# Scaling q on GpSimd ahead of its transpose and subtracting the maximum on TensorE, in a fused attention and feed-forward kernel

## The chip, the cores and the metric

The kernel runs on the 8 cores of one Trainium2 chip. The metric is the device time of the slowest core in microseconds (us); the time of a kernel is the median of its runs. Engines are named as in the profile: PE is TensorE (PEld its weight loads), DVE is VectorE, ACT is ScalarE, POOL is GpSimd, SP issues DMAs.

## The reference

Four sequences of 1024 tokens with 128 features. First a causal attention with one head of 128, added to its input and normalised over the features. Then six layers of this form, and at last their result is added to the input of the six and normalised again:

```
# x: (4, 1024, 128); shift: the upper 64 features come from the token before
qkv = shift(x) @ Wqkv[i]                 # 16 heads of 64
q = l2norm(q) * q_scale;  k = l2norm(k) * k_scale
q, k = rotary(q) * scale, rotary(k) / scale
sim = 8 * q @ k.T                        # windows of 32 queries, this window's
sim = where(allowed, sim, -big)          # 32 keys and the 32 before them
x = softmax(sim) @ v @ Wo[i] + x
h = layernorm(shift(x)) * g + b
a, gate = split(h @ W1[i] + b1)          # 2 x 341
x = (a * gelu(gate)) @ W2[i] + b2 + x
```

## The kernel before

Each of the 8 cores takes one half of one sequence: 640 tokens (some are computed twice, so that no core waits for another), which are 5 tiles of 128 tokens. Six layers make 30 tiles, numbered T = 0 to 29 throughout. A tile passes through a pipeline: projection of k and q (six products of 512 columns each in three parts, because the operands are split in a high and a low part), squares on ScalarE, rotation on VectorE (t1 and t2, by a table with the scales in it), sums of squares, a floor, the power -0.5 on GpSimd, addition of the two rotated parts on GpSimd, turns (transposes on TensorE) of q and k, scores, maxima, exponentials, turn of the probabilities p, weighing of v, normalisation (`share`), turn of the output o, and output projection. The feed-forward part works on chunks of tiles, (0,1), (2,3) and (4), with a mean, a variance and a spread on TensorE, and the products `up` and `down`.

In the kernel before, k is scaled with its norm by VectorE (`scale_k`) ahead of its turn. q is not: it is turned raw, and its norm `rn` comes in as the `scale` of the exponential, with `nb` = -max * norm as its `bias`. Both differ from head to head, so ScalarE runs one exponential per head, 16 a tile, each 128x64:

```
for n in range(HALF * j, HALF * (j + 1)):
    e = nc.scalar.activation(prob[:, n * DH:(n + 1) * DH], banks(4, 2)[:, n * DH:(n + 1) * DH], ACT.Exp,
                             bias=nb[:, T % 2, n:n + 1], scale=rn[:, T % 2, 0, n:n + 1])
```

Each engine has a list of pieces written out by hand, which it runs in that order once per step s: `at_tile(s - 2, scores, 0)` is the first half of the scores of tile s - 2, `at_chunk(s, mean)` the mean of the chunk whose step is s (chunks have the steps 5l+4, 5l+6 and 5l+8 of layer l), and `at_weights` rounds or splits a piece of the next layer's weights. The numbers in different engines' lists are offset against each other and only semaphores bind them. An engine never goes past a piece that waits. Tile 0 or 2 or 4 of the next layer can be fetched (`fetch`: xs_hi on ScalarE, then xs_lo on VectorE by L1016 and L1017) only when `add_y` (L1176) has written x of the chunk before.

PSUM's 8 banks are shared: q in 0 and 1, k in 2 and 3, scores and weighed values in 4 and 5, all turns and v in turn in 6 and 7. Bank 4 also holds mean, variance and spread; banks 2, 3 and 0 `up`, bank 2 `down`, bank 1 the output projection.

Lines of the profile: L598 turns, L619 to L621 projections, L655 and L659 scores, L671 weighing, L680 output projection, L694 variance, L725 down, L845 and L850 squares, L894 exponentials, L1036 and L1040 rotations, L1092 maxima (`top`), L1100 `bias`, L1122 `share`, L1086 `scale_k`, L472 and L477 powers of q and k, L481 and L485 additions of k and q, L339 splits of weights, L1145 `add_eps`.

## Time and profile before

| | |
|---|---|
| time, median of 3 runs | 683.07 us |
| lowest and highest | 682.84 and 687.04 us |
| span of the profiled execution, slowest core (6) | 680.5 us |
| spans of the 8 cores | 678.2 to 680.5 us |
| median minus that span | 2.6 us |
| mean granted clock of TensorE, core 6 | 0.957 of full |

The span runs from the first to the last instruction of a core; for the profiled execution no time other than this span stands in the records, so it is set beside the median of the runs. Busy shares tell how much of the span an engine worked, and the timeline and the waits tell which engine was late at a given place. A layer takes some 100 us, and layers repeat closely from one to the next.

### The profile page before, as it was taken

How to read it: one execution, taken by the hardware profiler on the slowest of the kernel's cores; microseconds unless marked ns; L12 is line 12 of the kernel's file. 1: busy time of each engine (PE TensorE's matmuls, PEld its weight loads, DVE VectorE, ACT ScalarE, POOL GpSimd, SP SyncE). 2: the span in 40 equal slices, each digit the busy share in tenths (PEclk: the TensorE clock that was granted, in tenths of full speed). 3: DMA queues.
4: the chain of work that ended last, by engine and by line, in shares of the span. 5: the costliest groups of instructions: out<-in, count | busy, mean ns of one | idle time of the engine just before them, and what ended most of it. 6: DMA issues, size and time to landing. Idle time of an engine off the chain costs nothing.

```text
span 680.5 us, 18068 instructions; the slowest of 8 cores (678.2 to 680.5 us)
## 1 busy us (share of the span) xinstructions
PE 573.6 (84%) x6585; PEld 463.4 (68%) x6615; DVE 562.1 (83%) x932; ACT 521.1 (77%) x1115; POOL 421.2 (62%) x204
## 2 busy tenths in 40 slices
PE   5776788989889979889789888899888889889784
PEld 2554667767677757677667677777677777677673
DVE  0867788989988989998989898988898988989443
ACT  3534878979879979889979789979788879788731
POOL 7637676676676675766665776766675765656201
PEclk9987799989989999999999999999899999999975
DMA  8222323253432242433243333253323222222200
GB/s 222 77 78 67 97 73 87 63 106 79 114 94 66 60 112 73 114 95 73 67 111 87 95 87 75 79 113 98 81 74 75 63 56 71 59 59 53 63 1 19
DMA packets 34592, 55.10 MB, mean 81 GB/s; under 512 B 9806, under 2 KB 14156, under 8 KB 34508
## 3 DMA queue, kind: packets, MB, share of 16 engines
q1 hardware_dynamic: 31258, 50.45, 29.6%
q10 hardware_dynamic: 3250, 3.52, 1.8%
q8 instruction: 54, 0.88, 0.6%
q14 instruction: 30, 0.25, 0.1%
HBM read 22.14 MB, written 0.33 MB: 33 GB/s over the span
## 4 chain that ended last, share of the span: by engine, by line
PE 41%; DVE 29%; issue 14%; POOL 7%; ACT 2%; DVEq 1%; POOLq 0%; ACTq 0%
PE ps L598 9%; PE ps L671 8%; DVE t L1040 6%; PE ps L619 4%; POOL rn L472 4%; DVE t L1036 4%; DVE mx L1092 4%; PE ps L621 4%; PE ps L620 4%; DVE nb L1100 3%; DVE ss L1068 3%; PE ps L680 3%; DVE gl L1169 3%; POOL sqc L490 2%; PE ps L725 2%
## 5 line engine op out<-in xcount | busy, mean ns | idle before, releaser
L894 ACT ACTIVATE prob<-ps,nb,rn 128x64 f32<-128x64 f32 x480 | 149.5, 430 | 24.1 <-DVE nb L1100 23.4
L472 POOL TENSOR_TENSOR rn<-ss,half 128x16 f32<-128x16 f32 x30 | 87.3, 2909 | 87.5 <-DVE ss L1077 87.4
L477 POOL TENSOR_TENSOR rn<-ss,half 128x16 f32<-128x16 f32 x30 | 87.2, 2906 | 21.3 <-DVE ss L1081 21.3
L485 POOL TENSOR_TENSOR t<-t 128x1024 f32<-128x1024 f32 x30 | 71.2, 2373 | 31.6 <-DVE t L1040 31.5
L598 PE MATMUL ps<-ident,t 128*128 128x128 f32 x480 | 72.9, 280 | 18.6 <-ACT vsb L874 15.6
L481 POOL TENSOR_TENSOR t<-t 128x1024 f32<-128x1024 f32 x30 | 74.0, 2466 | 23.2 <-DVE t L1040 23.2
L1036 DVE TENSOR_TENSOR t<-ps,rot 128x1024 f32<-128x1024 f32 x60 | 73.2, 1219 | 17.0 <-ACT sq L845 10.6
L598 PEld LDWEIGHTS ps<-ident,t 128*128 128x128 f32 x480 | 55.1, 142 | 38.7 <-issue 28.8
L1040 DVE TENSOR_TENSOR t<-ps,rot 128x512 f32<-128x512 f32 x120 | 76.7, 680 | 0.0
L868 ACT COPY kpad<-ps 64x512 f32<-64x512 f32 x120 | 69.2, 577 | 2.6 <-PE ps L598 1.1
L659 PE MATMUL ps<-kpad,qT 128*32 128x128 f32 x1920 | 66.6, 281 | 4.4
L619 PE MATMUL ps<-wqk_lo,xs_hi 128*128 128x512 f32 x120 | 57.6, 480 | 6.0 <-DVE xs_lo L1017 6.0
L659 PEld LDWEIGHTS ps<-kpad,qT 128*32 128x32 f32 x1920 | 50.0, 111 | 18.2 <-issue 18.1
L680 PEld LDWEIGHTS ps<-oT,wo 128*128 128x128 f32 x480 | 59.7, 196 | 2.8 <-issue 0.2
L671 PE MATMUL ps<-vbd,pT 128*32 128x128 f32 x1920 | 60.1, 278 | 0.3 <-DVE ysh L1159 0.3
L680 PE MATMUL ps<-oT,wo 128*128 128x128 f32 x480 | 60.1, 280 | 0.0
L671 PEld LDWEIGHTS ps<-vbd,pT 128*32 128x32 f32 x1920 | 52.1, 112 | 11.1 <-issue 11.1
L1100 DVE SCALAR_TENSOR_TENSOR nb<-mx,rn 128x8 f32<-128x8 f32 x60 | 53.8, 896 | 5.9
L828 ACT COPY pT<-ps 128x512 f32<-128x512 f32 x60 | 34.5, 600 | 29.7 <-PE ps L598 29.5
L598 PE MATMUL ps<-ident,on 128*128 128x128 f32 x240 | 39.3, 288 | 18.6 <-DVE on L1122 18.6
L828 ACT COPY oT<-ps 128x512 f32<-128x512 f32 x60 | 35.1, 585 | 20.0 <-PE ps L598 19.4
L621 PE MATMUL ps<-wqk_hi,xs_hi 128*128 128x512 f32 x120 | 50.2, 418 | 0.0
(130 smaller groups left out, 1422.1 us busy)
## 6 DMA issues: line engine op xcount, KB each, us to landing
vbd<-vsb SPq DMA_DIRECT2D x480, 64.0 KB, 2.0
raw<-in_wqkv SPq DMA_DIRECT2D x18, 512.0 KB, 4.0
rot<-in_rot SPq DMA_DIRECT2D x6, 640.0 KB, 4.8
wo<-in_wo ACTq DMA_DIRECT2D x5, 512.0 KB, 4.2
raw<-in_w SPq DMA_DIRECT2D x6, 341.0 KB, 3.3
qk_sc<-in_qk_sc SPq DMA_DIRECT2D x6, 128.0 KB, 6.1
w<-in_w ACTq DMA_DIRECT2D x5, 128.0 KB
t<-in_xT SPq DMA_DIRECT2D x1, 512.0 KB, 3.6
```

Of the source, the lines that this page charges most:

```text
L472: nc.gpsimd.tensor_tensor(rn[:, T % 2, 1, :], ss[:, T % 2, 1, :], half[:, :], ALU.pow).then_inc(k_norm, 1)
L477: nc.gpsimd.tensor_tensor(rn[:, T % 2, 0, :], ss[:, T % 2, 0, :], half[:, :], ALU.pow).then_inc(q_norm, 1)
L598: mm = nc.tensor.transpose(ps[:, bank, m * P:(m + 1) * P], src[:, o:o + P], ident[:, :])
L619: nc.tensor.matmul(ps[:, bank, :], xs_hi[:, T % 2, :], lo, start=True, stop=False)
L621: return nc.tensor.matmul(ps[:, bank, :], xs_hi[:, T % 2, :], hi, start=False, stop=True)
L659: mm = nc.tensor.matmul(ps[w * WIN:(w + 1) * WIN, 4 + j, (m % 4) * P:(m % 4 + 1) * P], qT[:, T % 2, m, w * WIN:(w + 1) * WIN], kpad[:, m, ...
L671: mm = nc.tensor.matmul(ps[w * WIN:(w + 1) * WIN, 4 + m // 4, (m % 4) * P:(m % 4 + 1) * P], pT[:, m, w * WIN:(w + 1) * WIN], vbd[:, T % 2, ...
L680: mm = nc.tensor.matmul(ps[:, 1, 0:P], wo[:, m, :], oT[:, m, :], start=(m == 0), stop=(m == PAIRS - 1))
L894: e = nc.scalar.activation(prob[:, n * DH:(n + 1) * DH], banks(4, 2)[:, n * DH:(n + 1) * DH], ACT.Exp, bias=nb[:, T % 2, n:n + 1], scale=r ...
L1036: nc.vector.tensor_tensor(by_head(t1[:, g, :]), src, cos, ALU.mult).then_inc(done, 1)
L1040: nc.vector.tensor_tensor(by_head(t2[:, g, :])[:, :, e:e + DH // 2], src[:, :, DH // 2 - e:DH - e], sin, ALU.mult).then_inc(done, 1)
L1100: nc.vector.scalar_tensor_tensor(out=nb[:, T % 2, heads], in0=mx[:, T % 2, heads], scalar=-1.0, in1=rn[:, T % 2, 0, heads], op0=ALU.mult, ...
```

## The change

q is multiplied by its norm on GpSimd (`scale_q`), behind the addition and both powers and ahead of its turn. The scores then need no factor. The maximum is written negated, in the type float32r, by the reduction itself (`top`), and TensorE adds it to the scores in PSUM with a product of the identity and the 8 negated maxima, each repeated over its 64 columns (`lower`). One exponential of 128x512 then serves 8 heads, two a tile. `bias` and its tensors go. The norms stay powers on GpSimd. All five lists are reordered, in position and in offset; the rest of the first attention (`rest_of_first`) runs at step -3 on each engine, ahead of all pieces of tiles.

```diff
-        mx = sb("mx", [P, 2, HEADS])
-        nb = sb("nb", [P, 2, HEADS])
+        identr = sb("identr", [P, P], F32R)
+        nmax = sb("nmax", [P, 2, HEADS], F32R)
...
-        STEPS = range(-3, ALL + 9)
+        STEPS = range(-3, ALL + 26)
...
                 def norm_q(T):
                     pool.wait_ge(q_low, T + 1)
-                    after(pool, exp_done, 2 * (T - 1))
+                    after(pool, q_ready, T - 1)
...
+                def scale_q(T):
+                    pool.wait_ge(q_added, T + 1)
+                    pool.wait_ge(q_norm, T + 1)
+                    nc.gpsimd.tensor_tensor(by_head(t1[:, 0, :]), by_head(t1[:, 0, :]), per_head(rn[:, T % 2, 0, :]), ALU.mult).then_inc(q_ready, 1)
...
+                    at_chunk(s - 13, deviation)
+                    at_weights(s - 15, split_weights, W1_PIECE)
+                    at_chunk(s - 22, last_deviation)
+                    at_weights(s - 13, split_weights, Q_PIECE)
+                    at_weights(s - 13, split_weights, V_PIECE)
...
+                    at_tile(s - 13, add_k)
+                    at_tile(s - 13, add_q)
+                    at_tile(s - 13, norm_k)
+                    at_tile(s - 13, norm_q)
+                    at_tile(s - 13, scale_q)
+                    at_weights(s - 13, split_weights, K_PIECE)
+                    at_chunk(s - 12, squares)
...
                 def turn_q(T, j):
-                    pe.wait_ge(q_added, T + 1)
+                    pe.wait_ge(q_ready, T + 1)
...
+                def lower(T, j):
+
+                    if T == 0:
+                        pe.wait_ge(identr_ready, 1)
+                    pe.wait_ge(top_ready[j], T + 1)
+                    top = nmax[:, T % 2, HALF * j:HALF * (j + 1)]
+                    nc.tensor.matmul(ps[:, 4 + j, :], identr[:, :], per_head(top, HALF), start=False, stop=True,
+                                     skip_group_check=True).then_inc(lowered, 1)
...
+                    at_chunk(s - 4, up, 1)
+                    at_tile(s - 5, scores, 0)
+                    at_tile(s - 6, turn_o, 0)
+                    at_tile(s - 6, turn_o, 1)
+                    at_tile(s - 5, scores, 1)
+                    at_tile(s - 5, lower, 0)
+                    at_chunk(s - 4, up, 2)
+                    at_tile(s - 6, outputs)
+                    at_chunk(s - 4, down)
+                    at_tile(s - 5, lower, 1)
+                    if s == -3:
                         rest_of_first()
...
+                    at_tile(s - 4, values, 0)
+                    at_chunk(s - 3, mean)
+                    at_tile(s - 4, values, 1)
+                    at_tile(s - 5, turn_p, 0)
+                    at_tile(s - 3, project_k)
+                    at_tile(s - 5, turn_p, 1)
+                    at_tile(s - 3, project_q, 0)
+                    at_tile(s - 4, turn_q, 0)
+                    at_chunk(s - 3, variance)
+                    at_tile(s - 4, turn_k, 0)
+                    at_tile(s - 4, turn_k, 1)
+                    at_chunk(s - 5, last_turn)
+                    at_tile(s - 3, project_q, 1)
+                    at_chunk(s - 3, spread)
+                    at_tile(s - 4, turn_q, 1)
+                    at_tile(s - 5, weigh)
+                    at_chunk(s - 3, up, 0)
...
+                nc.scalar.copy(identr[:, :], ident[:, :]).then_inc(identr_ready, 1)
...
-                    act.wait_ge(nb_ready[j], T + 1)
+                    act.wait_ge(lowered, 2 * T + j + 1)
                     act.wait_ge(s1_pv, TILES)
-                    for n in range(HALF * j, HALF * (j + 1)):
-                        e = nc.scalar.activation(prob[:, n * DH:(n + 1) * DH], banks(4, 2)[:, n * DH:(n + 1) * DH], ACT.Exp,
-                                                 bias=nb[:, T % 2, n:n + 1], scale=rn[:, T % 2, 0, n:n + 1])
-                    e.then_inc(exp_done, 1)
+                    nc.scalar.activation(prob[:, j * 512:(j + 1) * 512], ps[:, 4 + j, :], ACT.Exp).then_inc(exp_done, 1)
...
+                    at_tile(s - 7, fetch_one_of, 2)
+                    at_tile(s - 8, copy_v, 0)
+                    at_tile(s - 9, copy_p, 0)
+                    at_weights(s - 7, round_weights, V_PIECE)
+                    at_tile(s - 7, square_k)
...
+                    at_tile(s - 8, exps, 0)
+                    at_tile(s - 6, fetch_one_of, 4)
...
+                    at_tile(s - 8, exps, 1)
+                    at_chunk(s - 7, next_ff)
+                    at_tile(s - 6, fetch_one_of, 0)
...
-                    after(dve, nb_ready[h], T - 1)
-                    nc.vector.tensor_reduce(mx[:, T % 2, HALF * h:HALF * (h + 1)], by_head(ps[:, 4 + h, :]), AX.X, ALU.max).then_inc(mx_ready[h], 1)
-
-                def bias(T, h):
...
+                    nc.vector.tensor_reduce(nmax[:, T % 2, HALF * h:HALF * (h + 1)], by_head(ps[:, 4 + h, :]), AX.X, ALU.max,
+                                            negate=True).then_inc(top_ready[h], 1)
...
+                    at_tile(s, fetch_one_of, 4)
+                    at_tile(s - 1, scale_k)
+                    at_chunk(s, centre)
+                    at_tile(s, fetch_one_of, 2)
+                    at_tile(s, fetch_one_of, 0)
+                    at_tile(s - 1, copy_v, 1)
+                    at_tile(s - 2, total)
+                    at_chunk(s, add_eps)
+                    at_tile(s - 2, inverse)
+                    at_tile(s + 2, next_rot)
+                    at_chunk(s, diagonal)
+                    at_tile(s, rotate_k0)
+                    at_chunk(s, normed)
+                    at_tile(s, rotate_k1)
+                    at_chunk(s, low_part)
+                    at_chunk(s - 4, last_normed)
+                    at_tile(s, rotate_q0)
+                    at_tile(s - 2, share)
+                    at_tile(s, rotate_q1)
+                    at_chunk(s - 2, last_sum)
+                    at_tile(s, sum_k)
+                    if s == -3:
                         rest_of_first()
...
+                    at_tile(s - 1, top, 0)
+                    at_tile(s, floor_k)
+                    at_tile(s, sum_q)
+                    at_tile(s + 1, fetch_one_of, 1)
+                    at_chunk(s, hidden, 0)
+                    at_chunk(s, hidden, 1)
+                    at_chunk(s, hidden, 2)
+                    at_tile(s - 1, top, 1)
+                    at_tile(s - 2, add_x)
+                    at_tile(s, floor_q)
+                    at_chunk(s + 1, shift)
+                    at_tile(s + 1, fetch_one_of, 3)
+                    at_chunk(s, add_y)
```

## Rows read from the trace of the kernel before

**Rows 1.** The page, busy time of the engines:

```profile
PE 573.6 (84%) x6585; PEld 463.4 (68%) x6615; DVE 562.1 (83%) x932; ACT 521.1 (77%) x1115; POOL 421.2 (62%) x204
```

**Rows 2.** Waits of all engines: who, for whom, us in total, times, longest:

```profile
ACT prob L894 <- DVE nb L1100: 23.4, 13, 4.0
...
PE ps L725 <- DVE gl L1169: 21.9, 17, 1.8
...
PE ps L598 <- DVE on L1122: 18.6, 13, 2.3
```

**Rows 3.** TensorE's timeline, 313 to 414 us: start, length, instructions, [idle before]:

```profile
313.77 0.60 PE L598 MATMUL ps<-ident,t 128*128 128x128 f32 x4
...
325.67 1.53 PE L725 MATMUL ps<-gl,w 128*128 128x256 f32 x6 [1.27 <-DVE gl L1169]
...
333.71 1.03 PE L598 MATMUL ps<-ident,t 128*128 128x128 f32 x8
...
354.10 0.60 PE L598 MATMUL ps<-ident,t 128*128 128x128 f32 x4
...
374.03 1.03 PE L598 MATMUL ps<-ident,t 128*128 128x128 f32 x8
...
379.16 0.66 PE L598 MATMUL ps<-ident,on 128*128 128x128 f32 x4 [0.93 <-DVE on L1122]
...
387.19 0.63 PE L598 MATMUL ps<-ident,t 128*128 128x128 f32 x4 [0.95 <-ACT vsb L874]
...
392.06 0.60 PE L598 MATMUL ps<-ident,t 128*128 128x128 f32 x4
...
413.50 0.60 PE L598 MATMUL ps<-ident,t 128*128 128x128 f32 x4
```

**Rows 4.** Groups by form, whole span: busy us, mean ns of one, idle before:

```profile
L1100 DVE SCALAR_TENSOR_TENSOR nb<-mx,rn 128x8 f32<-128x8 f32 x60 | 53.8, 896 | 5.9
...
L1086 DVE TENSOR_TENSOR t<-t,rn 128x1024 f32<-128x1024 f32 x30 | 42.8, 1426 | 4.7 <-POOL rn L472 4.4
...
L894 ACT ACTIVATE prob<-ps,nb,rn 128x64 f32<-128x64 f32 x480 | 149.5, 430 | 24.1 <-DVE nb L1100 23.4
...
L778 ACT ACTIVATE t<-ps,nm 128x512 f32<-128x512 f32 x1 | 0.7, 688 | 0.1
...
L619 PE MATMUL ps<-wqk_lo,xs_hi 128*128 128x512 f32 x120 | 57.6, 480 | 6.0 <-DVE xs_lo L1017 6.0
...
L472 POOL TENSOR_TENSOR rn<-ss,half 128x16 f32<-128x16 f32 x30 | 87.3, 2909 | 87.5 <-DVE ss L1077 87.4
...
L485 POOL TENSOR_TENSOR t<-t 128x1024 f32<-128x1024 f32 x30 | 71.2, 2373 | 31.6 <-DVE t L1040 31.5
```

**Rows 5.** Timeline of VectorE and GpSimd, 300 to 332 us:

```profile
301.04 2.36 POOL L485 TENSOR_TENSOR t<-t 128x1024 f32<-128x1024 f32 x1 [1.30 <-DVE t L1040]
301.69 1.73 DVE L1100 SCALAR_TENSOR_TENSOR nb<-mx,rn 128x8 f32<-128x8 f32 x1
...
306.11 0.15 DVE L1100 SCALAR_TENSOR_TENSOR nb<-mx,rn 128x8 f32<-128x8 f32 x1
...
306.42 2.91 POOL L472 TENSOR_TENSOR rn<-ss,half 128x16 f32<-128x16 f32 x1 [3.02 <-DVE ss L1077]
...
308.70 0.28 DVE L1016 TENSOR_TENSOR xs_lo<-xT,xs_hi 64x128 fp32r<-64x128 f32 x1
...
330.84 1.66 POOL L339 TENSOR_TENSOR w_lo<-raw,w_hi 128x682 fp32r<-128x682 f32 x1
331.28 2.30 DVE L1086 TENSOR_TENSOR t<-t,rn 128x1024 f32<-128x1024 f32 x1
```

**Rows 6.** VectorE's timeline, both halves of a layer:

```profile
312.78 0.16 DVE L1145 TENSOR_SCALAR var<-ps 128x2 f32<-128x2 f32 x1 [1.17 <-PE ps L694]
...
320.63 1.28 DVE L1040 TENSOR_TENSOR t<-ps,rot 128x512 f32<-128x512 f32 x2
...
380.15 1.28 DVE L1040 TENSOR_TENSOR t<-ps,rot 128x512 f32<-128x512 f32 x2
```

More of the change, by code:

```diff
@@ L168, in build @@
         k_parts, q_parts, k_added, q_added = (sem(n) for n in ("k_parts", "q_parts", "k_added", "q_added"))
-        k_ready = sem("k_ready")
+        k_ready, q_ready = sem("k_ready"), sem("q_ready")
         turned = {n: sem(f"{n}_turned") for n in "qkpov"}
         copied = {n: sem(f"{n}_copied") for n in "qkpo"}
-        nb_ready = [sem(f"nb_ready{i}") for i in range(2)]
-        mx_ready = [sem(f"mx_ready{i}") for i in range(2)]
+        top_ready = [sem(f"top_ready{i}") for i in range(2)]
         v_copied = [sem(f"v_copied{i}") for i in range(2)]
         v_moved, k_carried = sem("v_moved"), sem("k_carried")
-        s_done, exp_done = (sem(n) for n in ("s_done", "exp_done"))
+        s_done, lowered, exp_done = (sem(n) for n in ("s_done", "lowered", "exp_done"))
+        identr_ready = sem("identr_ready")
         den_ready, rden_ready, pv_done, on_ready = (sem(n) for n in ("den_ready", "rden_ready", "pv_done", "on_ready"))
@@ L752, in _ @@
-                    at_chunk(s - 1, up, 2)
-                    at_tile(s - 2, scores, 1)
-                    at_chunk(s - 1, down)
-                    at_tile(s - 1, values, 0)
-                    at_tile(s - 3, outputs)
-                    at_tile(s - 1, values, 1)
-                    at_tile(s - 1, turn_q, 0)
-                    at_chunk(s, mean)
-                    at_tile(s, project_k)
-                    at_tile(s - 2, turn_p, 0)
-                    at_chunk(s, variance)
-                    at_tile(s - 2, turn_p, 1)
@@ L764, in _ @@
-                    at_tile(s, project_q, 0)
-                    at_tile(s - 1, turn_k, 0)
-                    at_chunk(s, spread)
-                    at_tile(s - 1, turn_k, 1)
+                    at_chunk(s - 4, up, 1)
[5 more added lines that the diff above has]
+                    at_chunk(s - 4, up, 2)
@@ L929, in _ @@
-                    at_tile(s + 2, copy_k, 0)
-                    at_chunk(s + 3, gain)
-                    at_weights(s + 3, round_weights, V_PIECE)
-                    at_tile(s + 3, square_q)
+                    at_tile(s - 7, fetch_one_of, 2)
[3 more added lines that the diff above has]
+                    at_tile(s - 7, square_k)
+                    at_tile(s - 9, copy_p, 1)
@@ new lines, in _ @@
+                    at_tile(s - 8, copy_q, 0)
+                    at_tile(s - 8, copy_k, 0)
+                    at_tile(s - 7, square_q)
+                    at_tile(s - 6, fetch_one_of, 1)
+                    at_chunk(s - 7, gain)
+                    at_tile(s - 8, copy_q, 1)
+                    at_tile(s - 8, copy_k, 1)
+                    at_tile(s - 7, carry_k)
+                    at_tile(s - 6, fetch_one_of, 3)
+                    at_chunk(s - 7, gates, 0)
+                    at_tile(s - 9, copy_o, 0)
@@ L933, in _ @@
+                    at_weights(s - 6, round_weights, K_PIECE)
+                    at_tile(s - 9, copy_o, 1)
+                    at_chunk(s - 7, gates, 1)
+                    at_chunk(s - 7, gates, 2)
+                    at_weights(s - 7, round_weights, W1_PIECE)
+                    at_tile(s - 8, exps, 0)
+                    at_tile(s - 6, fetch_one_of, 4)
+                    at_weights(s - 6, round_weights, Q_PIECE)
+                    at_tile(s - 9, next_wo)
                     if s == -3:
```

91 lines of the change are left out of this document (1 added, 90 removed).

## The prediction, made before the change was run

> **What bounds the kernel now.** I read the busy times first [rows 1]: TensorE 84%, VectorE 83%, ScalarE 77%, GpSimd 62%. No engine is full, so the time is set by waits that go round between them. The table of waits names those that can matter [rows 2]: TensorE waits 21.9 us for the gated products of the feed-forward part ahead of its second layer, 18.6 us for the normalised attention output, and ScalarE waits 23.4 us for the bias of the exponentials. Then TensorE's timeline over one layer [rows 3]. I cut it at the moment when the first projection of q is through and the next turn starts. These cuts lie at 313.77, 333.71, 354.10, 374.03, 392.06 and 413.50, so five windows of 19.94, 20.39, 19.93, 18.03 and 21.44 us make a layer of 99.7 us, and six such layers nearly the whole span. A window with a chunk of feed-forward (the first, third and fifth, tiles 4, 1 and 3 of a layer) differs from a light one (second and fourth, tiles 0 and 2). In the first window TensorE idles once, 1.27 us, so 18.67 us is its work: this window is nearly TensorE's own. In the fourth it idles 0.93 + 0.95 us of 18.03, so its work is at most 16.15: light windows have slack.
>
> **What the lock costs.** The bias on VectorE is 8 numbers a partition, yet it takes 896 ns on average, 53.8 us in all [rows 4]. The timeline tells why [rows 5]: at 301.69 it takes 1.73 us and ends with GpSimd's addition of q (301.04 + 2.36 = 303.40); at 306.11, with nothing on GpSimd, it takes 0.15 us. The scaling of k shows the same: 2.30 us at 331.28 beside a subtraction on GpSimd, 1.43 us on average. So a VectorE instruction with both inputs in SBUF waits until GpSimd's running tensor instruction is over. A power on GpSimd is no such thing: the low part at 308.70 took 0.28 us in the middle of the power from 306.42 to 309.33.
>
> **The change part by part.**
> VectorE loses 60 biases, 53.8 us, 1.8 us a tile; nothing takes their place, since the maximum is only negated as it is written (bounds: 0 to 0.1 us each; I take 0). The addition of q now runs beside reductions, which read one input.
> ScalarE loses 16 exponentials a tile, 149.5 / 30 = 5.0 us, and gets two of 128x512, 0.69 us each by the one such row [rows 4]: 3.6 us a tile off. It was not the bound; the gain is that probabilities, and with them the maxima's banks, are ready earlier.
> TensorE gets two products of 128x512 a tile. The nearest row is 480 ns with its fill, the spacing behind it about half [rows 4]; bounds 0.1 and 0.48, I take 0.3, so 0.6 us a window, or 18 us (6 to 29) over 30 tiles where TensorE is the bound. In light windows it lies in slack. The first waits for a maximum whose reduction now stands behind the rotation of q and the sum of k on VectorE: about 0.3 us of wait in a chunk window. The turn of p, the second projection and all behind them queue behind that wait.
> GpSimd gets one multiplication of 128x1024 a tile. The addition of the same size takes 2.37 us and is the nearest row; a subtraction of 682 elements takes 1.66, the same 2.4 ns an element [rows 5], and the dearest instruction on GpSimd is the power at 2.9. Bounds 2.3 and 2.9, I take 2.4. More than its cost, its place counts: q is turned only after it. GpSimd's list per tile is now add k, add q, power k, power q, scale q, so from the end of q's rotation to the start of the turn lie 2.4 + 2.9 + 2.9 + 2.4 + 0.1 = 10.7 us [rows 4]. Before, only the addition lay there.
> The order: the down product now stands behind the output projection, which covers the gated products: 1.27 us a chunk window back. The turn of the output stands behind weighing and half the scores: the 0.93 us back. Variance stands behind the first turn of q, and spread behind the second projection of q: these are steps of a chain to the statistics' diagonal (from 312.78 some 1.4 us, an estimate, with GpSimd's small power in its middle [rows 6]) which VectorE waits in ahead of rotating k. Under it TensorE has two turns of k and one projection, so TensorE does not wait, but VectorE's rotation of q ends later. Weighing waits for the same spread bank, 0.4 us. DMAs: moves of v, loads of weights and their splits keep their tile; the earlier split of k's and q's weights puts 2.4 us each ahead of add k, inside slack up to 0.9 us.
>
> **Windows after, from these.** Light window: q's rotation ended at 380.15 + 1.28 = 381.43, 7.4 us into the window [rows 6]; the same order of producers holds, say 7.2. 7.2 + 10.7 = 17.9 us, more than TensorE's 16.15 + 0.6. Tile 0 has the rounding of v's weights ahead of the square of k on ScalarE (estimate: twice the elements of the 0.69 us row, so 1 to 1.4 us, half of it in slack; I take 0.6): 18.5. Tile 2 has two weight splits and the scaling of the rotary table: 18.8. Chunk window: 18.67 + 0.5 (variance was just ahead of the cut before; estimate from four short products, 0.60 at 313.77) + 0.6 + waits 0.5 = 20.3. The fifth: half-size chunk, TensorE some 18.8, but q's rotation ends at about 8.9 (before, in the first window, 320.63 + 1.28 - 313.77 = 8.1 [rows 6], plus the later spread), 8.9 + 10.7 = 19.6. Sum: 20.3 + 18.5 + 20.3 + 18.8 + 19.6 = 97.5 us a layer, 2.2 less; six layers 13 us. Start: the rest of the first attention now comes ahead of tile 0 on every list, tile 1's projection waits for the same work either way: 0. End: powers and scale in series (+5.3) against shorter exponentials and no bias (3.6 + 1.8): 0. The profiled execution spans 680.5 us, 2.6 under the median of 683.1; 683.1 - 13 = **670 us**.
>
> **Rivals.**
> A, the lock strikes in the hand-over to the next layer, slower. After a chunk window (tiles 4 and 1) the next projection needs x: down product, addition of x (the down product began 325.67 - 313.77 = 11.9 us into the window; less the wait of 1.27, plus the first turn of q 0.4, variance 0.5, weighing's wait 0.4, first lowering with its wait 0.6, output projection 1.7, it is 14.2; the product 1.2 and the addition with its start 0.5 make 15.9), then on VectorE scaling of k, 1.2 us where nothing blocks it, until 17.1, then the two low parts of xs, 0.3 us each, until 17.75. Scaling of q on GpSimd starts at the rotation's end plus addition and two powers, 9.3 + 2.4 + 2.9 + 2.9 = 17.5 to 17.6. If a low part starts after that, it waits to the end of scale q at 19.95, and the projection starts, the rest of a low part included, up to 2.65 us later. It decides at a few tenths of a us, finer than I can sum. For it: rows 5 show such waits, and the two starts nearly coincide. Against: the low parts come first by my sum. Both chunks in five layers: 10 x 2.65 = 26.5, 683.1 - 13 + 26.5 = 697 us. One of the two: 683.
> The Trainium skill (SBUF — State Buffer, Who interferes with whom) states that a VectorE instruction with two SBUF inputs blocks against any GpSimd instruction that reads SBUF. By that rule the powers would hold the pair too; here the low part of 0.28 us in the midst of a power disagrees.
> A2, powers hold the pair as well when scale q follows at once: scaling of k (15.9) waits until 17.55, low parts end at 19.3, scale q moves to 21.7, window 22.0: 1.7 x 10 = 17, 687 us. The row at 308.70 speaks against it.
> B, GpSimd's chain rules more than I sum: were q's rotation or the chain later by 0.75 us (scale q 2.8 rather than 2.4, rotation 0.35 later), three windows grow by 0.75: 2.2 us a layer, and the gain is gone, 683 us.
> C, TensorE bound and better fed: products at 0.1 us, no waits in chunk windows: 19.3 + 17.9 + 19.3 + 17.9 + 19.0 = 93.4, or 38 us less: 645 us.
>
> **How the numbers follow.** The forecast (655 to 677) 0.46; A in both chunks 0.25, in one 0.11; A2 0.03; B 0.10; C 0.05. A measurement of this kernel can tell about 1% from no change, 676 to 690 us. Faster: forecast and C, 0.51. Same: B, A in one and A2, most of it: 0.22. Slower: A and a rest of A2: 0.27. The likeliest case alone runs from 655 to 677; the range for 8 in 10 leaves out C and the far end of A: 655 to 699 us.
>
> **What would show it.** Right: no bias rows, VectorE near 508 us busy, ScalarE near 410, GpSimd near 492; light windows end in a wait of the turn of q for GpSimd, 1 to 2 us; TensorE's wait for gated products gone. Scale q at 2.4 us. Rival A: low-part rows (L1016 and L1017 now) above 2 us, and TensorE waiting for xs_lo ahead of the projection. A2: the scaling of k at some 3 us. B: waits for q's turn in chunk windows too. What would make me wrong beyond these: a low part of the normalised chunk that loses the pair to add k, which starts 0.1 us after it; that costs 2.1 us a chunk window, and works like A.

## The result: 1.4% slower, not 2% faster

| | before | after | after / before, 95% interval |
|---|---|---|---|
| time, median of 4 runs each | 684.64 us | 694.0 us | 1.014 [1.0104, 1.0176] |
| lowest and highest | 682.84, 687.04 | 691.51, 694.67 | |
| span of the profiled execution | 680.5 us | 691.9 us (core 1) | |

Forecast were 670 us and a range of 655 to 699. The time lies in the range and on its far side: 24 us above the forecast. Two of the four runs of the kernel before took 686 and 687 us; in the later sets of runs its medians are 682.9 to 683.4 us, and every ratio below is taken within its own set. The page of the kernel after, busy time of the engines, beside [rows 1]:

```profile
PE 593.0 (86%) x6675; PEld 473.6 (68%) x6675; DVE 528.0 (76%) x872; ACT 418.2 (60%) x696; POOL 475.2 (69%) x234
```

ScalarE lost 103 us of work (forecast 111) and VectorE 34 (forecast 54), and the time rose all the same. The groups by form of the kernel after, beside [rows 4]:

```profile
L490 POOL TENSOR_TENSOR t<-t,rn 128x1024 f32<-128x1024 f32 x30 | 58.1, 1938 | 4.3
...
L911 ACT ACTIVATE prob<-ps 128x512 f32<-128x512 f32 x60 | 35.8, 597 | 42.8 <-PE ps L676 41.9
...
L676 PE MATMUL ps<-nmax,identr 128*128 128x512 f32 x60 | 29.9, 499 | 3.8 <-DVE nmax L1106 3.8
...
L1092 DVE TENSOR_SCALAR ss<-ss 128x16 f32<-128x16 f32 x30 | 25.5, 850 | 0.0
```

Scaling q took 1.94 us, less than the 2.4 I took. TensorE's timeline of the kernel after, cut like [rows 3] where the first projection of q is through and the next turn starts (here the first turn of q):

```profile
301.39 0.66 PE L604 MATMUL ps<-ident,t 128*128 128x128 f32 x4 [0.67 <-POOL t L490]
...
318.86 0.63 PE L604 MATMUL ps<-ident,prob 128*128 128x128 f32 x4 [0.96 <-ACT vsb L892]
...
321.86 0.60 PE L604 MATMUL ps<-ident,t 128*128 128x128 f32 x4
...
326.29 1.95 PE L686 MATMUL ps<-vbd,pT 128*32 128x128 f32 x64 [0.80 <-DMA vbd<-vsb]
...
340.09 0.63 PE L604 MATMUL ps<-ident,prob 128*128 128x128 f32 x4 [0.63 <-ACT vsb L892]
...
343.09 0.60 PE L604 MATMUL ps<-ident,t 128*128 128x128 f32 x4
...
350.08 0.39 PE L661 MATMUL ps<-maskw,identb 128*128 128x512 bf16 x1 [1.48 <-DVE on L1128]
...
361.99 0.66 PE L604 MATMUL ps<-ident,t 128*128 128x128 f32 x4
...
383.11 1.34 PE L604 MATMUL ps<-ident,t 128*128 128x128 f32 x8
384.81 0.63 PE L604 MATMUL ps<-ident,t 128*128 128x128 f32 x4 [0.36 <-ACT qT L846]
...
390.39 0.39 PE L661 MATMUL ps<-maskw,identb 128*128 128x512 bf16 x1 [1.92 <-DVE on L1128]
390.71 1.80 PE L665 MATMUL ps<-kpad,qT 128*32 128x128 f32 x32
392.43 1.97 PE L604 MATMUL ps<-ident,on 128*128 128x128 f32 x8
...
403.35 0.66 PE L604 MATMUL ps<-ident,t 128*128 128x128 f32 x4 [0.48 <-POOL t L490]
```

| window, us | tile 4 | tile 0 | tile 1 | tile 2 | tile 3 | layer |
|---|---|---|---|---|---|---|
| before | 19.94 | 20.39 | 19.93 | 18.03 | 21.44 | 99.7 |
| forecast | 20.3 | 18.5 | 20.3 | 18.8 | 19.6 | 97.5 |
| after | 21.23 | 18.90 | 21.12 | 20.24 | 20.47 | 102.0 |
| before, mean of 5 layers | 19.94 | 20.45 | 19.92 | 18.59 | 21.20 | 100.1 |
| after, mean of 5 layers | 21.01 | 18.78 | 21.14 | 19.58 | 20.51 | 101.0 |

The first and the third row are one layer, the one that the prediction read, and this layer misleads. Tile 2's window is long where the granted clock falls in it: 19.54, 17.94, 18.03, 19.52 and 17.94 us in five layers of the kernel before, 20.13, 18.79, 20.24, 20.17 and 18.56 in the kernel after; the clock fell in each one above 19.5. Over these five layers on all 8 cores that is 16 of 40 such windows before and 19 of 40 after, so the change hardly altered it, but the layer read had the full clock before and the low one after. By the means a layer is 0.9 us worse, and not 2.2.

Nor do the layers hold all of it. TensorE's timeline at tile 0's first projection, the first cut and the last, kernel before:

```profile
35.35 0.79 PE L619 MATMUL ps<-wqk_lo,xs_hi 128*128 128x512 f32 x1 [5.44 <-DVE xs_lo L1017]
...
76.64 1.04 PE L598 MATMUL ps<-ident,t 128*128 128x128 f32 x8
...
632.45 1.12 PE L598 MATMUL ps<-ident,t 128*128 128x128 f32 x8 [0.37 <-ACT pT L828]
```

and kernel after:

```profile
44.05 0.76 PE L625 MATMUL ps<-wqk_lo,xs_hi 128*128 128x512 f32 x1
...
82.56 1.99 PE L604 MATMUL ps<-ident,t 128*128 128x128 f32 x12
...
644.79 1.09 PE L604 MATMUL ps<-ident,t 128*128 128x128 f32 x8 [1.00 <-POOL t L490]
```

With the rest of the first attention ahead of all tiles, tile 0's first projection starts 8.7 us later and the first cut lies 5.9 us later. The 28 windows between the first and the last cut take 6.4 us more (562.2 against 555.8), what follows 0.9 less (47.1 against 48.0): together the 11.4 us by which the spans differ. On every core the first cut is later (75.9 to 77.8 us before, 80.1 to 83.2 after).

In the chunk windows (tiles 4 and 1) the wait for the gated products is gone as forecast, but TensorE's idle time is the same as before, 1.56 and 1.27 us against 1.41: it now waits at the weighing (0.80) and at the turn of the probabilities (0.63). In light windows TensorE waits at the first scores for the `share` (1.48 and 1.92 us), because scores and weighed values use the same banks, and since the reordering nothing stands between the two.

Tile 2's window shows the loop through GpSimd, one of two ways on which a light window hangs. Its timeline on VectorE and GpSimd, kernel after:

```profile
382.22 3.47 DVE L345 TENSOR_TENSOR rot<-rot,qk_sc 128x1280 f32<-128x1280 f32 x1
385.65 1.23 DVE L1051 TENSOR_TENSOR t<-ps,rot 128x1024 f32<-128x1024 f32 x1
...
390.25 1.28 DVE L1055 TENSOR_TENSOR t<-ps,rot 128x512 f32<-128x512 f32 x2
...
391.60 2.35 POOL L485 TENSOR_TENSOR t<-t 128x1024 f32<-128x1024 f32 x1 [1.09 <-DVE t L1055]
...
394.07 2.90 POOL L472 TENSOR_TENSOR rn<-ss,half 128x16 f32<-128x16 f32 x1
398.34 2.91 POOL L477 TENSOR_TENSOR rn<-ss,half 128x16 f32<-128x16 f32 x1 [1.37 <-DVE ss L1096]
401.39 1.90 POOL L490 TENSOR_TENSOR t<-t,rn 128x1024 f32<-128x1024 f32 x1
```

Turn of q and k (383.11), rotation of the next k into the same buffer t1 (385.65), rotation of q (to 391.5), addition, power, a wait of 1.37 us for q's floor on VectorE, power, scaling, and at 403.35 the next turn of q. Each tile has to go round once, and the turn of k, which frees t1, stands behind the turn of q, which waits for the scaling. The other way leaves GpSimd out: turn of k, rotations, `share`, the scores that wait for it, and TensorE's list from there to the next turn of k. The first experiments below tell the two apart.

Last the place of rival A, the timeline of VectorE and GpSimd at the hand-over to the next layer, kernel after:

```profile
339.42 0.28 DVE L1031 TENSOR_TENSOR xs_lo<-xT,xs_hi 64x128 fp32r<-64x128 f32 x1
339.73 0.29 DVE L1032 TENSOR_TENSOR xs_lo<-xT,xs_hi 64x128 fp32r<-64x128 f32 x1
...
340.08 1.91 POOL L490 TENSOR_TENSOR t<-t,rn 128x1024 f32<-128x1024 f32 x1
```

The low parts end at 340.02, the scaling starts at 340.08. Rival A did not happen.

### The profile page after: what moved, and what is told of

It reads as the page before. It is cut to its first block, busy times and chain, and to the rows that moved or that the text cites. A ratio compares the mean times of both kernels' runs of the same rounds, so it can differ in the third digit from the quotient of the medians.

```text
span 691.9 us, 17685 instructions; the slowest of 8 cores (687.4 to 691.9 us)
## 1 busy us (share of the span) xinstructions
PE 593.0 (86%) x6675; PEld 473.6 (68%) x6675; DVE 528.0 (76%) x872; ACT 418.2 (60%) x696; POOL 475.2 (69%) x234
## 4 chain that ended last, share of the span: by engine, by line
PE 43%; issue 15%; DVE 15%; POOL 10%; ACT 7%; SPq 6%; DMA 4%; ACTq 1%; DVEq 0%; POOLq 0%
PE ps L604 9%; PE ps L665 7%; PE ps L686 7%; SPq L407 6%; PE ps L695 6%; DVE on L1128 4%; DMA vbd<-vsb 3%; POOL rn L477 3%; DVE t L1051 3%; PE ps L661 2%; POOL t L490 2%; PE ps L676 2%; POOL rn L472 1%; ACT wqk_hi L332 1%; PE ps L740 1%
## 5 line engine op out<-in xcount | busy, mean ns | idle before, releaser
L1051 DVE TENSOR_TENSOR t<-ps,rot 128x1024 f32<-128x1024 f32 x60 | 73.1, 1219 | 36.8 <-PE ps L604 32.1
L846 ACT COPY oT<-ps 128x512 f32<-128x512 f32 x60 | 32.9, 588 | 55.6 <-PE ps L604 55.6
L911 ACT ACTIVATE prob<-ps 128x512 f32<-128x512 f32 x60 | 35.8, 597 | 42.8 <-PE ps L676 41.9
L490 POOL TENSOR_TENSOR t<-t,rn 128x1024 f32<-128x1024 f32 x30 | 58.1, 1938 | 4.3
L695 PEld LDWEIGHTS ps<-oT,wo 128*128 128x128 f32 x480 | 56.7, 192 | 3.1 <-issue 2.9
L626 PE MATMUL ps<-wqk_hi,xs_lo 128*128 128x512 f32 x120 | 48.9, 408 | 0.0
```

Source lines behind the costliest of these rows:

```text
L490: nc.gpsimd.tensor_tensor(by_head(t1[:, 0, :]), by_head(t1[:, 0, :]), per_head(rn[:, T % 2, 0, :]), ALU.mult).then_inc(q_ready, 1)
L695: mm = nc.tensor.matmul(ps[:, 1, 0:P], wo[:, m, :], oT[:, m, :], start=(m == 0), stop=(m == PAIRS - 1))
L1051: nc.vector.tensor_tensor(by_head(t1[:, g, :]), src, cos, ALU.mult).then_inc(done, 1)
```

## The experiments

Windows are given in the order tile 4, 0, 1, 2, 3, measured as above in the same layer. Edits with the sign `#` behind them are told in words.

**One half of the change alone.** The lists without the arithmetic, and the arithmetic in the old lists with the least moves that keep every producer ahead of its consumer:

```diff
+ bias(0), bias(1) behind top(0), top(1); 16 exponentials; no scale_q, no lower   # lists only
+ old lists; norm_q, scale_q behind norm_k; turn_q(0) behind turn_k(1);
+ lower(0) behind scores(1), lower(1) behind outputs                              # arithmetic only
```

> The new lists with the old arithmetic: q turned unscaled, biases back behind each maximum, 16 exponentials a tile, no product that lowers. Theory L (loop): what made the changed kernel slow is the loop of one tile: turn of q, turn of k, rotation of the next k (which overwrites what the turn of k reads), rotation of q, addition, two powers, scaling of q, turn of q. Without the scaling the turn of q needs only the addition, the loop is open, and the time falls to 675 to 686. Theory O (order): the reordered lists cost by themselves (statistics behind the turn of q, weighing behind the statistics), and the arithmetic gains; then this kernel is the slowest of all, 700 or more.

> The new arithmetic in the old lists, with the fewest moves that it needs: floor and power of q directly behind those of k and the scaling behind them, the first turn of q behind the turns of k, the two lowerings behind the second scores and the output projection. Here k is turned ahead of q, so the rotation of the next k does not wait for the scaling. Theory L: the loop does not hold k, so the gain of shorter exponentials and no biases comes out: 665 to 680. Theory O: also faster than before, by the same arithmetic, 665 to 680; a third theory A (arithmetic), by which powers and scaling in series cost more than they save wherever they stand, gives 690 or more.

Measured: 787.38 us, 1.1519 [1.1495, 1.1544], and 775.75 us, 1.1344 [1.1317, 1.1371]. So the first is the slowest of all, as theory O said, and the second above 690, as theory A said; theory L missed both. A row of the table of waits (us in total, times, longest) of the first:

```profile
PE ps L598 <- ACT vsb L874: 77.7, 29, 10.0
```

and of the second:

```profile
PE ps L709 <- POOL sqc L495: 50.9, 18, 4.0
```

In the new lists the long exponentials (2.53 us for 8) stand ahead of the copy of v, and TensorE waits up to 4.4 us a window for it. In the old lists the squares of the centred chunk stand behind the whole series on GpSimd, and the variance waits 2 to 4 us for them. The first cut lies at 87.0 us in the first and at 76.2 in the second, beside 82.6 after and 76.6 before: the later start belongs to the new lists and not to the arithmetic. The halves alone cost 104 and 92 us; their costs do not add to the change's 9, so the parts can't be priced this way. They are priced by leaving them out of the whole.

**Scaling and lowering left out.** No `scale_q` (the turn waits for the addition; the scores lack q's norm); no `lower` (the exponentials wait for the maximum; it is not subtracted); neither:

```diff
-                    at_tile(s - 13, scale_q)
...
-                    at_tile(s - 5, lower, 0)
-                    at_tile(s - 5, lower, 1)
```

> The changed kernel without the scaling of q (left out: q stays unscaled, the scores are wrong by the norms); q is turned after its addition, everything else stands. Theory L: the turn of q no longer waits for two powers and the scaling, some 5 to 8 us earlier; 672 to 682. Theory T: the turn of q waits for GpSimd only 7.4 us in all now, TensorE has no idle time elsewhere that this opens: 687 to 694.

> The changed kernel without the products that subtract the maximum (left out; the exponentials wait for the maximum itself). Theory T: 60 products at a spacing of 0.31 us and the wait for the maximum come off TensorE where it is the bound: 14 to 22 us, 672 to 680. Theory L: GpSimd's chain stays as it is, light windows stay at 18.9: 685 to 692.

> The changed kernel without the scaling of q and without both lowering products (the scores are then neither scaled by q's norm nor lowered by their maximum, and the exponential takes them times 0.001 to stay finite; its instruction is otherwise the same). Theory W: a window with a chunk is TensorE's own work plus its waits, a light one is the loop from one turn of q to the next. The two savings then add: 694.0 - 10.0 - 6.7 = 677 us, windows of 20.6 and 20.3 (chunks), 18.2 and 17.5 (light), 20.0 (fifth). Rival S: both removed pieces were covered by the same slack, or what stood behind them comes due; then the time stays at 681 to 684, as with one of them out. If it is above 684, the lists themselves are worse than the old ones even with nothing added to GpSimd and TensorE.

Measured: 684.02 us, 1.0013 [1.0001, 1.0025]; 687.33 us, 1.0058 [1.0039, 1.0077]; 677.23 us, 0.9917 [0.9895, 0.9938]. Against the 694.0 of the change, from another set of runs, scaling costs 10.0 us, lowering 6.7, both 16.8: they add, as theory W said. Taken by the ratios, each within its set, they are 8.7, 5.6 and 15.2 us. Between the first and the last cut (median of the cores, 561.2 us with both) it is 547.0, 554.3 and 538.8, so 14.2, 6.9 and 22.4 us less, of which a start later by another 1 to 3 us takes a part back. Without either, the new lists, short exponentials and no biases, are 0.8% faster than the kernel before, though these kernels leave out what the result needs: 16.6 us less between the cuts, 7.8 more ahead of them. Windows without scaling: 21.21, 18.60, 20.89, 17.98, 20.30. Tile 0's loses 0.3, tile 2's 2.3, of which 1.4 goes with the clock: it fell in none of the 40 windows of tile 2 without scaling. With the full clock in both, one layer earlier, it is 17.67 against 18.79, 1.1 us. So in tile 0's window the way over the `share` binds almost as hard as the one through GpSimd, and in tile 2's, with two weight splits ahead of the addition of k, the one through GpSimd is longer. TensorE's timeline without scaling, the ends of that window (it no longer waits at the turn):

```profile
378.48 1.34 PE L603 MATMUL ps<-ident,t 128*128 128x128 f32 x8
...
385.77 0.39 PE L660 MATMUL ps<-maskw,identb 128*128 128x512 bf16 x1 [1.92 <-DVE on L1127]
...
396.46 0.60 PE L603 MATMUL ps<-ident,t 128*128 128x128 f32 x4
```

Without lowering tile 4's and tile 1's windows lose 0.6 us each (20.64, 20.47). Light ones don't shrink where the clock is the same: tile 2's is 19.08, 18.79 in the kernel after; tile 0's 18.77 and 18.76 in the layers beside. In the layer shown tile 0's is 22.53, on this core alone (18.9 to 19.1 on the others): ScalarE's copy of v waited 3.5 us for a move of v by DMA, and TensorE 2.1 us for the copy. That is lowering's term as forecast: 0.6 where TensorE is the bound, nothing in light windows.

**The loop opened at one place each.** Both turns of k, with their copies, ahead of the first turn of q; both floors right behind q's sum; two buffers for the rotated k (for its room the normalised chunk is kept in the place of the centred one, two small buffers share a place and the mask is kept once); q scaled on VectorE:

```diff
+ turn_k(0), turn_k(1), turn_q(0), variance; copy_k(0), copy_k(1), copy_q(0)   # k first
+ sum_q, floor_k, floor_q                                                      # floors
+ t1k = [t1[:, 1, :], sb("t1k", [P, INNER])[:, :]];  xn = xc                   # two k
+ copy_v(1), scale_q on VectorE; variance ahead of turn_q(0)                   # q on VectorE
```

> The changed kernel with one move: both turns of k (and their copies on ScalarE) ahead of the first turn of q. Theory L: the rotation of the next k starts 1 to 2 us earlier in each window, light windows go from 18.9 to about 17.9 us, the layer from 102 to 97 or 98, the time to 668 to 678. Theory O: the time stays within 690 to 696, since statistics stay behind the turn of q. Theory A: 688 to 694, since the series of powers and scaling is as long as before.

> The changed kernel with both floors directly behind the sum of squares of q on VectorE. The floor of k then no longer stands under the addition of q on GpSimd (0.84 us of which it waited some 0.65), and the floor of q no longer behind the second maximum and the addition of x. Theory L: the power of q starts 0.2 to 1.4 us earlier, in all windows where the loop binds: 10.5 us of GpSimd's waits in all, of which 4 to 10 come off, 684 to 690. Theory O and A: 692 to 695.

> The changed kernel with two buffers for the rotated k, taken in turn by tile, so that the rotation of the next k does not wait for the turns of k (room comes from sharing two small buffers and from a mask that keeps one head's 64 columns and repeats them). Theory L, the loop over GpSimd alone: its 32 us of waits on VectorE go, the light windows fall to 17.9 us and the time to 675 to 683. Theory T (TensorE's own way): what binds is TensorE's work with the product that lowers, and the banks that weighed values and scores share: weighing waits for the normalised chunk, the scores for the normalised output; the two ways end within 0.3 us of each other, so opening one gives little: 688 to 694.

> The changed kernel with the scaling of q on VectorE (behind its half of the copy of v, 1.2 us instead of 1.9) and the variance ahead of the first turn of q. VectorE idles there, waiting for the variance 1.7 to 2.4 us in each window with a chunk. Both theories: the statistics come 0.5 to 1 us earlier, weighing waits less, light windows lose up to 0.8 us of the loop: 680 to 688. If the statistics are not on the way to the end, 692 to 695.

Measured: 720.07 us, 1.0536 [1.0517, 1.0554]; 695.6 us, 1.0174 [1.0158, 1.019]; 713.43 us, 1.0453 [1.0427, 1.0479]; 699.28 us, 1.0241 [1.0225, 1.0258]. None is faster than the change, and only with the floors is it the same within the intervals. With k first the four copies of k stand in a row on ScalarE, the variance comes later, and the chunk windows grow to 23; tile 2's fall to 17.9 where they were 18.79 with the same clock, which the loop explains, tile 0's stay at 18.8. With the floors early GpSimd no longer waits for q's, and tile 2's window is 19.33 us, but tile 0's grow by 0.3, and tile 2's of the layer before has 19.45 against 18.79, there with the low clock. Two buffers are worst in one window a layer, tile 3's, of 24.91 us. The timeline of VectorE, GpSimd and TensorE there:

```profile
309.73 1.28 DVE L1056 TENSOR_TENSOR t<-ps,rot 128x512 f32<-128x512 f32 x2
...
311.27 2.32 DVE L1171 TENSOR_TENSOR xn_lo<-xc,xn_hi 128x128 fp32r<-128x128 f32 x1 [0.26 <-ACT xc L922]
...
311.09 2.35 POOL L482 TENSOR_TENSOR t1k<-t1k,t 128x1024 f32<-128x1024 f32 x1 [3.04 <-DVE t L1056]
...
313.65 0.33 PE L730 MATMUL ps<-xn_hi,w_lo 128*128 128x128 f32 x1 [1.62 <-DVE xn_lo L1171]
...
316.45 1.94 PE L666 MATMUL ps<-kpad,qT 128*32 128x128 f32 x32
```

The low part of the normalised chunk, 128 columns, came 0.18 us behind the start of add k and took 2.32 us. This is the mishap that the prediction named last. TensorE waited 1.62 us for it, and then its granted clock was 0.54 from 314.6 to 322.0: the scores took 1.94 us, not 1.08. Scaling on VectorE puts 1.2 us ahead of the share; TensorE waits 2.7 us for it in tile 2's window, and again the scores behind take 1.94.

**One piece moved at each of the new waits.** The copy of v ahead of the casts of x; weighing ahead of the second turn of q; `normed` ahead of rotating k:

```diff
+ ScalarE: copy_v(0), fetch_one_of 2, fetch_one_of 0
+ TensorE: spread, weigh, turn_q(1), up(0)
+ VectorE: diagonal, normed, rotate_k0
```

> One move on ScalarE: the first copy of v stands ahead of the casts of x for the next tiles 2 and 0. Theory W: the turn of the probabilities starts 0.6 us earlier in each chunk window (waits for vsb of 0.63, 0.63 and 0.96 us a layer), at most 2.2 x 6 = 13 us off, 681 us. Rival A of the prediction, the lock: the low parts of x now end at 340.02 and the scaling of q on GpSimd starts at 340.08. Moved 0.6 us later they fall into its 1.9 us, and the projection's second product waits for them: two windows a layer get 1.3 us longer instead (1.9 less the 0.6), 694 + 10 x 1.3 = 707 us, with low-part rows near 2 us. If neither, 688 to 697.

> One move on TensorE: weighing stands ahead of the second turn of q. Theory B4 (the banks): in light windows the first scores wait for the share of the weighed values (1.5 and 1.9 us); with the turn of q (0.45 us) in between, the wait is 0.45 shorter, and the clock falls less often after it: -0.9 to -1.5 a layer, 685 to 689 us; chunk windows keep their length, because the weighing there waits anyway. Rival L (the loop): light windows end when the scaling of q is through, and the shorter wait comes back as a longer one at the turn of q; 692 to 695.

> One move on VectorE: normed (x minus mean times the spread) stands ahead of the first rotation of k. Theory W: the weighing waits for it (0.51, 0.80 and 0.51 us a layer, though the trace names the moves of v); these go, 1.8 x 6 = 11 us at most; VectorE waits some 0.9 us more ahead of rotating k, so squares, rotation of q and scaling of q end later by that, which light windows do not see (they hold no chunk) and chunk windows have slack for: 684 to 688. Rival: q's rotation is what ends the chunk windows, or the wait is for the moves of v as the trace says: 694, or above it by up to 0.9 x 18 = 16 us.

Measured: 719.44 us, 1.0524 [1.0498, 1.0549]; 738.59 us, 1.0806 [1.0787, 1.0825]; 708.95 us, 1.0395 [1.0366, 1.0423]. The first made the prediction's rival A come true. Its timeline of VectorE, GpSimd and TensorE at the hand-over:

```profile
351.15 0.28 DVE L1031 TENSOR_TENSOR xs_lo<-xT,xs_hi 64x128 fp32r<-64x128 f32 x1 [0.48 <-ACT xs_hi L837]
351.47 1.88 DVE L1032 TENSOR_TENSOR xs_lo<-xT,xs_hi 64x128 fp32r<-64x128 f32 x1
...
351.26 1.94 POOL L490 TENSOR_TENSOR t<-t,rn 128x1024 f32<-128x1024 f32 x1
...
353.40 0.79 PE L625 MATMUL ps<-wqk_lo,xs_hi 128*128 128x512 f32 x1 [2.02 <-DVE xs_lo L1032]
354.00 0.63 PE L626 MATMUL ps<-wqk_hi,xs_lo 128*128 128x512 f32 x1
```

The second low part began 0.6 us later after the start of the last exponentials than in the change (351.47 - 349.41 against 339.73 - 338.24), and took 1.88 us instead of 0.29. TensorE waited 2.02 us, and from 353.4 to 356.0 its granted clock was 0.50 (products of 0.63 us, 0.40 otherwise). Tile 4's window is 24.39 us, 3.2 longer; I had expected 1.3. In three of the ten hand-overs the clock stayed full behind the same wait of 2.02 us, and the window is 1.8 us longer there, so the clock is the larger part of the miss.

Weighing first missed both theories by 45 us. It pushes the second turn of q behind 1.95 us of weighing, and VectorE's rotation of the next q, which writes the t1 that this turn reads, waits for it. The share stands behind that rotation on VectorE, and the scores of every window behind the share. Its waits:

```profile
DVE t L1051 <- PE ps L604: 63.4, 42, 5.8
...
PE ps L661 <- DVE on L1128: 52.0, 29, 2.6
```

(32.1 us in 14 waits, and 21.8 in 13, in the kernel after.) TensorE waits 2.62 us at the scores in every light window, and its clock falls in all of them but one. `normed` first cut the wait at the weighing from 0.80 to 0.28 as expected, so that wait was for VectorE, not for the moves of v that the profile names; but rotation of k and low part came later by more, and the products `up` and the scores wait 0.5 and 0.6 us instead; the time lies where the rival had it, up to 16 us above the change.

**The scaling of the rotary table.** It takes 3.47 us beside the weight splits on GpSimd in four layers of six (1.75 on average before), ahead of rotation and share in tile 2's window. Moved where VectorE is idle, in the kernel after and in the kernel before:

```diff
-                    at_tile(s + 2, next_rot)
                     at_tile(s - 1, top, 1)
+                    at_tile(s + 2, next_rot)
```
```diff
+                    at_tile(s - 1, next_rot)
                     at_chunk(s - 1, add_eps)
...
-                    at_tile(s - 2, next_rot)
```

> The changed kernel with the scaling of the next layer's rotary table behind the second maximum on VectorE (idle there, with only a power on GpSimd) instead of ahead of rotating k. Theory R: in tile 2's window rotation of k and the share come 1.5 us earlier (rotation of k then waits for the turns of k, which are through at 384.4), the wait for the share falls from 1.9 to some 0.4 us, the clock does not fall there, and the rotary row takes 1.5 us; window 20.2 to 18.0-18.5, six times: 681 to 684 us. Rival G (GpSimd's series): add k waits for the two weight splits until 387.9 either way, add q, two powers and scaling follow, so the wait moves to the turn of q; the window stays above 18.8 and the time at 688 to 692.

> The kernel before with the same piece moved: the rotary scaling one tile earlier, just ahead of the epsilon of the variance, where VectorE is idle 1.2 us, instead of ahead of rotating k in tile 0's window. Theory R: the share in that window (TensorE waits 2.25 us for it) comes 1.5 us earlier; window 20.4 to 18.9, at most 6 x 1.5 = 9 us off, 674 us; 678 if the piece, 1.5 us against 1.2 us idle and beside the squares on GpSimd, delays the diagonal. Rival: the piece meets the squares on GpSimd (0.6 to 1.5 us) and holds back the variance that the normalised chunk waits for: 683 to 690.

Measured: 694.12 us, 1.0147 [1.0109, 1.0184], and 680.33 us, 0.9943 [0.9924, 0.9962]. VectorE's timeline of the first, in tile 2's window:

```profile
384.94 1.23 DVE L1051 TENSOR_TENSOR t<-ps,rot 128x1024 f32<-128x1024 f32 x1 [3.34 <-PE ps L604]
...
395.62 1.48 DVE L345 TENSOR_TENSOR rot<-rot,qk_sc 128x1280 f32<-128x1280 f32 x1
```

The row is back at 1.48 us, and the window is 20.23 us as before the move (19.1 in three other layers, where the clock stayed full): 3.34 us of wait for the turn of k took the place of the 3.47. The late rotary scaling only filled a wait that the loop makes. In the kernel before, where nothing turns q after a series on GpSimd, the same move gives 0.6% (tile 0's window 19.54 us instead of 20.39, tile 4's 20.47 instead of 19.94). About half of that comes with the clock, which fell in 8 of 40 windows of tile 2 and not in 16, at 1.6 us each: one window a core. It is the one version measured that does the whole computation and beats both.

## Why the prediction was wrong

- **What bounds the kernel, and the lock.** Held. The lock works on VectorE instructions with two inputs in SBUF as read; the scaling of q is such an instruction, as the moved copy of v showed. It reaches further than I read: the floor of k, one input of 16 numbers, now stands under the addition of q and takes 850 ns on average, 213 before. 30 x 0.64 = 19 us, and VectorE is busy 528 us, not 508. The Trainium skill (SBUF — State Buffer, Who interferes with whom) counts `tensor_scalar` among the operations that can take the shared pair, in modes with two ports and when its operands meet their conditions, and says that whichever issues second is fully blocked; the rows agree: the floor that began at 332.77 took 0.84 us, to 333.61, and the addition of 331.21 ended at 333.58.
- **Prices of the new instructions.** Lowering 0.6 us a window where TensorE is the bound, none in light ones: right. Scaling q 1.94 us instead of 2.4, exponentials 0.60 instead of 0.69: on the safe side, and no help. ScalarE's and VectorE's savings did not shorten the kernel against the one before; in the new lists they are needed, as the 787 us with the long exponentials show.
- **Chunk windows: the step that failed first.** TensorE's own work was forecast as 18.67 + 0.5 + 0.6 = 19.77 and measured as 21.23 - 1.56 = 19.67. Its waits were forecast as 0.5 (though I had named 0.3 for the first lowering and 0.4 for the weighing, 0.7) and measured as 1.56 and 1.27. I took the 1.27 us before the gated products off, and did not ask what the output projection and a turn of q had covered where they stood before, between the down product and the projection: the chain down product, addition of x, casts, copy of v and low parts. With them gone the turn of the probabilities waits 0.63 us for a copy behind the casts. ScalarE's timeline at the hand-over, kernel after, where the down product starts at 336.38 and the turn at 340.09:

```profile
338.73 0.28 ACT L836 CAST xs_hi<-xT 64x128 fp32r<-64x128 f32 x1
...
339.36 0.59 ACT L892 COPY vsb<-ps 128x512 f32<-128x512 f32 x1
```

  With that copy ahead of the casts (719.44 us) this wait is gone and the low parts bring another, of 2.02 us: the slack there is short on both sides. The weighing's 0.4 was 0.5 to 0.8; the lowering's 0.3 did not come. Together 0.8 to 0.9 us a chunk window in the layer shown, 0.7 and 0.8 in the mean of five.
- **The start: the second step that failed.** I put it at nothing, since "tile 1's projection waits for the same work either way". That projection starts 2.5 us later (57.16 against 54.62), as it waits 6.2 us for the low part of x; tile 0's lowerings and its scaling then hold TensorE for 1.7, 1.9 and 2.1 us, and the first cut is 5.9 us later. In the old lists, with the same arithmetic, it lies at 76.2. The end, put at nothing too, gave back 0.9.
- **The fifth window.** I gave it 19.6 from GpSimd's chain. TensorE's 18.8 of work was right, but three waits (0.21, 0.52, 0.96) stand on it, 1.7 with the small ones: 20.47.
- **Light windows.** I worked them out as one pass from the rotation of q to its turn, 18.5 and 18.8, and got 18.90 and, where the clock stayed, 18.79 (282.60 to 301.39). The length was nearly right, the reason only half. I took the rotation's start from the window before, and not from the turn of k that has to free t1. The 0.93 us that I had back at the turn of the output came back as 1.48 and 1.92 us at the scores, which wait for the same `share`; with the scaling left out these waits are still there and tile 0's window is 18.60. And the sign that I named, a wait of 1 to 2 us at the turn of q, is 0.48 or 0.67 us where a window of tile 2 ends (403.35, 301.39) and too short to be listed where that of tile 0 ends (361.99). In tile 2's window the clock fell behind the 1.92 us in three of five layers of this core: granted 0.53 from 390.7 to 394.0, and the window was 20.24. That is 1.4 us in such a layer, 0.8 in the mean, that no step of mine held; but the kernel before has it in two of five as well, so it belongs as much to my reading of the one layer with 18.03 as to the change.
- **Sum.** By spans the miss is 24.4 us: 691.9 measured, 680.5 - 13 = 667.5 forecast. The windows between the cuts were to fall by 13 and rose by 6.4, which is 19.4 of it; the start is 5.9, the end -0.9. In the layer shown the misses are 0.9, 0.4, 0.8, 1.4 and 0.9 us, 4.5 in all; six times that is 27 and looks like the whole, but in the mean of five layers it is 3.5. The time within the range is no merit of the sum: the range reached to 699 for rival A, which did not occur.
- **Rivals.** A gave 697, close to the 694 measured, but it did not occur; its margin was 0.06 us, and moving the low parts by 0.6 us set it off. Its price of up to 2.65 us came out as 1.8 where the clock stayed and 2.7 to 3.3 where it fell. Of B (GpSimd's chain) the mechanism holds in tile 2's window, with 1.1 us. The waits that made the result in the chunk windows, and the start, stand in no rival. The mishap named last did not occur in the kernel after; it did with two buffers for k.
- **What stays open.** Why the clock falls behind an idle time of 1.92 us in some layers and not in others, and in none of tile 2's windows without the scaling, where the same wait occurs. Whether the rest of the first attention, put back to its old place in the new lists, would return the 5.9 us: no run moved it alone. And which of the many orders would serve the scaled q best: seven moves of one to four pieces were tried, none gained.

## What to carry to other kernels

When a list is reordered, count for each piece what it covered where it stood, as well as what it covers where it goes: a wait of 1.3 us taken from one place came back at two others. Count the start and the end as well as the layers: half of this loss lay ahead of the first window. And compare several layers, as the one read may hold a stretch at the low clock in one kernel and not in the other. Here 103 us taken off ScalarE and 34 off VectorE bought less than 0.3 us added twice a tile on TensorE and 1.9 on GpSimd cost. Where a schedule is this tight, price a step by leaving it out of the whole kernel; half of a change in the other half's order says only that the two belong together.

## What the runs showed of the hardware

- An idle time of some 2 us on TensorE can cost as much again, and need not. Behind waits of 1.62, 1.92 and 2.02 us its granted clock was 0.50 to 0.54 of full, nearly all at the lower of its two levels (1.2 GHz), and 32 score products took 1.80 to 1.94 us instead of 1.08. In tile 2's window of the kernel with q on VectorE this is so in every layer with a wait of 2.7 to 3.1 us, in the kernel after (1.92 us) in three of five; behind 2.02 us the clock stayed full in three of ten hand-overs. In the kernel before it fell behind waits of 0.93, 0.95 and 0.60 us in two of five, and those windows took 19.5 us and not 18.0.
- GpSimd's product of 128x1024 with a factor repeated over 64 columns took 1.94 us, its sum of two full operands 2.37.
- Weight splits on GpSimd and a rotary scaling on VectorE, all of two SBUF inputs, waited for each other in turn: the scaling, begun at 382.22, ended 1.35 us after the first split (384.34), and the second split, begun at 384.30, 2.26 us after the scaling (385.69). The scaling took 3.47 us and the two splits 5.97, apart 1.48 and 4.71.
